# PNA column loop: a block's 50 count products in four parts paced by column groups, deviation products of the block in hand ahead of them

**Trace summary.** The page is one execution under the profiler, slowest core; times in us unless marked ns, Lnnn a source line. Parts: engine busy times, 40 slices in busy tenths (PEclk is TensorE's granted clock), DMA queues, the critical chain, the costliest instruction groups (busy, mean ns, idle before and its releaser), DMA issues.

```text
span 3330.9 us, 50270 instructions
## 1 busy us (share of the span) xinstructions
PE 2387.4 (72%) x11894; PEld 1349.2 (41%) x11895; DVE 2180.6 (65%) x6836; ACT 673.1 (20%) x1443; POOL 1276.9 (38%) x1321
## 2 busy tenths in 40 slices
PE   7988869988795989666555667665567676666672
PEld 3433335564463655433333444333334433333341
DVE  8888767647426244766666767666667576666775
ACT  0235551241203010300000133000111330000112
POOL 4000000000200000577777506777774077777730
PEclk9999989999797989877787869777778688777885
DMA  3122337526451634555666306665552066656511
GB/s 129 59 98 98 138 145 251 199 94 224 153 191 40 200 126 138 182 192 194 194 194 197 119 5 206 195 197 192 191 192 89 19 211 199 202 194 194 192 53 39
DMA packets 151694, 510.13 MB, mean 153 GB/s; under 512 B 32178, under 2 KB 51280, under 8 KB 150720
## 3 DMA queue, kind: packets, MB, share of 16 engines
q1 hardware_dynamic: 94254, 348.65, 29.8%
q0 software_dynamic: 43536, 93.43, 10.8%
q10 hardware_dynamic: 13826, 67.12, 5.0%
HBM read 278.95 MB, written 230.13 MB: 153 GB/s over the span
## 4 chain that ended last, share of the span: by engine, by line
PE 30%; DVE 24%; issue 16%; POOL 13%; DMA 10%; ACT 3%; DVEq 3%; ACTq 0%; POOLq 0%
POOL rows_g L634 13%; PE psum L1552 10%; DMA rows_g<-a_dram,idx_now 9%; PE psum L1499 8%; DVE run L816 4%; DVE run L1083 3%; DVE run L1080 2%; PE psum L1772 2%; PE psum L1508 1%; PE psum L1753 1%; DMA at_part<-part_now 1%; PE psum L1791 1%; PE psum L1787 1%; DVE var_tmp L1026 1%; DVE onehot_key L745 1%
## 5 line engine op out<-in xcount | busy, mean ns | idle before, releaser
L634 POOL DMA_INDIRECT rows_g<-a_dram,idx_now x1173 | 1141.9, 974 | 1056.0 <-DMA a_dram<-g 699.4
L1552 PE MATMUL psum<-hs,slab 128*128 128x384 bf16 x6600 | 1161.3, 337 | 87.3 <-DVE hs L798 56.3
L1552 PEld LDWEIGHTS psum<-hs,slab 128*128 128x128 bf16 x6600 | 667.4, 101 | 605.0 <-issue 209.4
L1080 DVE SCALAR_TENSOR_TENSOR run<-run,mask_pt,rows_g 128x128 f32<-128x128 f32 x1170 | 405.4, 347 | 379.1 <-DMA rows_g<-a_dram,idx_now 334.8
L1712 PE MATMUL psum<-identity,std_now 128*128 128x128 f32 x75 | 34.4, 458 | 525.8 <-ACT std_now L1399 525.8
L1083 DVE SCALAR_TENSOR_TENSOR run<-run,mask_pt,rows_g 128x128 f32<-128x128 f32 x1170 | 403.2, 345 | 0.0
L1499 PE MATMUL psum<-onehot_key,onehot_lane 128*128 128x512 bf16 (+1 forms) x1968 | 355.8, 337 | 42.9 <-issue 26.1
L745 DVE TENSOR_SCALAR onehot_key<-key_row,key_at 128x1600 bf16<-128x1600 f16 x492 | 309.4, 629 | 0.0
L1399 ACT ACTIVATE std_now<-var_now,eps 128x128 f32<-128x128 f32 x75 | 30.1, 401 | 1268.2 <-DVE var_now L1042 1268.2
L1499 PEld LDWEIGHTS psum<-onehot_key,onehot_lane 128*128 128x128 bf16 x1968 | 157.8, 99 | 223.6 <-DVE onehot_key L745 39.5
L1712 PEld LDWEIGHTS psum<-identity,std_now 128*128 128x128 f32 x75 | 13.4, 178 | 553.6 <-ACT std_now L1399 553.2
(11 more groups left out here) (304 smaller groups left out, 2842.2 us busy)
## 6 DMA issues: line engine op xcount, KB each, us to landing
slab<-at_part SPq DMA_DIRECT2D x200, 800.0 KB, 4.6
scan_dram<-run SPq DMA_DIRECT2D x291, 512.0 KB, 2.8
at_part<-part_now ACTq DMA_DIRECT2D x50, 800.0 KB, 3.7
sums_dram<-run ACTq DMA_DIRECT2D x43, 576.0 KB, 2.9
rows_g<-a_dram,idx_now POOLq DMA_INDIRECT x1173
rows_g<-in_attr SPq DMA_DIRECT2D x43, 148.5 KB
a_dram<-g SPq DMA_DIRECT2D x15, 320.0 KB, 2.5
agg<-sel_dram SPq DMA_DIRECT2D x3, 1600.0 KB, 8.3
```

What stands on the lines that cost most here:

```text
L634: nc.gpsimd.indirect_dma_start(rows_g[:, slot, j, :], None, a_dram, bass.IndirectOffsetOnAxis(ap=idx_now[:, slot, j:j + 1], axis=0)).then_ ...
L1080: V.scalar_tensor_tensor(at[:, 0:D], before[:, 0:D], mark, rows, ALU.add, ALU.max).then_inc(s_run, 1)
L1552: T_.matmul(ps[:, 0:3 * D], counts[:, k * P:(k + 1) * P], hs[:, k, at:at + 3, :].rearrange("p s f -> p (s f)"), start=(k == 0), stop=False ...
```

**Old kernel.**

- median of three runs: 3340.88 us (3340.07 to 3341.19)
- profiled execution, own time: 3332.72 us
- its span: 3330.9 us
- TensorE matmul busy: 2387.4 us (72%)
- VectorE busy: 2180.6 us (65%)
- GpSimd busy: 1276.9 us (38%)
- ScalarE busy: 673.1 us (20%)
- mean granted TensorE clock: 0.842 of full speed

**Reference program.**

```python
msg = jnp.concatenate([h[src], h[dst]], axis=-1) @ Mw.T + Mb
s1 = jax.ops.segment_sum(msg, dst, num_segments=N)
s2 = jax.ops.segment_sum(msg * msg, dst, num_segments=N)
mx = jax.ops.segment_max(msg, dst, num_segments=N)
mn = jax.ops.segment_min(msg, dst, num_segments=N)
mean = s1 / degc
var = jax.nn.relu(s2 / degc - mean * mean)
std = jnp.sqrt(var + STD_EPS)
agg = jnp.concatenate([mx, mn, std, var], axis=-1)
h_neigh = jnp.concatenate([agg, agg * (logd / DELTA), agg * (DELTA / logd)], axis=-1)
u = jnp.concatenate([h, h_neigh], axis=-1) @ Uw.T + Ub
```

**Change tried.**

`products_of` is split off from `count_products`. `block` issues the first 24 slices in four parts of six; ahead of each part, in every block but the first, it waits for the running scan (`s_run`, two steps per column, so 2 * Q = 8 per group) to have reached 4b-2, 4b-1, 4b and 4b+1 groups. The last slice follows the fourth part as before. In the loop `turn_var` and `var_products` of block b now stand ahead of the count products of block b+1.

```diff
+            def products_of(banks, ats, counts, ks):
                 for k in ks:
                     for ps, at in zip(banks, ats):
                         T_.matmul(ps[:, 0:3 * D], counts[:, k * P:(k + 1) * P], ...
 
+            def count_products(pe, banks, ats, counts, ks, flag, c, b, slot=0):
+                products_of(banks, ats, counts, ks)
                 with pe.If(flag > 0):
...
-                def block(b, slot, turn):
+                def block(b, slot, turn, paced=True):
+                    banks, ats, counts = [bank(2 + 2 * slot), bank(3 + 2 * slot)], (0, 3), slab[slot]
                     pe.wait_ge(s_slab[slot], 16 * turn + (16 * loads_before(l, slot) + 16))
                     pe.wait_ge(s_agg, b + (NB * (CALLS + l) + 2))
-                    count_products(pe, [bank(2 + 2 * slot), bank(3 + 2 * slot)], (0, 3), slab[slot],
-                                   range(NB - 1), flag, l + CALLS, b)
-
-                block(0, 0, 0)
+                    part = (NB - 1) // RING
+                    for c in range(RING):
+                        ks = range(part * c, part * c + part)
+                        if paced:
+                            pe.wait_ge(s_run, 2 * Q * RING * b + (2 * T * l + 2 * Q * (c - 2)))
+                        if c < RING - 1:
+                            products_of(banks, ats, counts, ks)
+                    count_products(pe, banks, ats, counts, ks, flag, l + CALLS, b)
+
+                block(0, 0, 0, False)
                 with pe.Fori(0, NB // 2) as turn_:
                     for half in range(2):
-                        block(2 * turn_ + (1 + half), 1 - half, turn_ + half)
                         turn_var(2 * turn_ + half)
                         var_products(2 * turn_ + half)
+                        block(2 * turn_ + (1 + half), 1 - half, turn_ + half)
```

More of the change, by code:

```diff
@@ L1547, in sums @@
                 return one
-            def count_products(pe, banks, ats, counts, ks, flag, c, b, slot=0):
+            def products_of(banks, ats, counts, ks):
                 for k in ks:
```

**Effect.** New time over old: 1.0046, so close to no change.

The changed kernel takes 3351.82 us (median of nine runs, 3350.80 to 3358.32) against 3338.57 us for the kernel before (ten runs, 3332.69 to 3341.19). The ratio is 1.0046, interval 1.0036 to 1.0056: slower by about 15 us (0.0046 * 3338.57); the medians lie 13.25 us apart. The profiled execution took 3350.87 us against 3332.72, its span 3349.1 us against 3330.9: 18.2 us apart. The profiled execution of the kernel before lies at the fast end of its ten runs.

A forecast was written before the change was run, and what follows sets the result against it. The prediction took GpSimd's gathers to bound the column loop and put the loss at the layers' ends: net 7.5 us per layer, three layers, 22.5 us, giving 3363 us, range 3351 to 3378.

The forecast's parts named there:

- The tail: Layer's end: block 23's reduction moves 6.7 us later, block 24's 8 us, and the layer's end with it; net 7.5 us per layer.
- half a microsecond given back: Carry products at a layer's end: a warmer TensorE gives back a little, leaving net 7.5 us of the 8 us.
- the forecast's own cycle of 15.5 to 17.2 us: Layer's end: block 24's reduction follows block 23's by this cycle, near 2524, plus 8 us.
- the strongest rival: Tail: TensorE, no longer idle before, runs last deviation and carry products near twice as fast, some 8 us per layer back: 3341 us; within 0.2%: 0.07.
- The loop: Column loop: the cycle still fits and gathers keep the pace; later slab load bunches the stores, 0 to 1 us per layer.
- The pacing waits: Column loop: four waits cost next to nothing; three ask for columns already behind the deviations in hand, the fourth one group more.

**Why the prediction was right.**

The forecast was slower, 3363 us in a range of 3351 to 3378, and the kernel took 3351.82. That is inside by 0.8 us, less than its runs scatter (3350.80 to 3358.32), so that it fell inside is luck; the direction and the cause are not. The cause was right, the tail's loss was put 1.6 us per layer too low, and a gain of the loop was not foreseen.

**The main cause, shown.** For each block of 128 nodes TensorE makes 50 count products (the sums over the block's edges), VectorE reduces them between its running scans over columns of 128 gathered edges, and TensorE turns and multiplies the result (the deviation products). The change took from TensorE the lead of one block that its count products had. In the middle of the column loop nobody notices: a block's 50 products end 4.1 us before VectorE reduces them (2490.63 against 2494.72). But VectorE does the reductions of the last two blocks behind two and three groups of columns, not four. There the order deviation turn, deviation products, 50 count products takes 16.2 to 17.2 us from one reduction to the next, where before, not waiting, it came to the next one after 9.3 and 14.3 to 15.6 us. So both reductions wait, 5.51 and 5.87 us in the second layer, and the last columns, the last store and the carry (a scan and 50 matmuls that close the loop) stand behind them. With the lead put back for these two blocks alone the kernel took 3331.4 us, 20 us less than the changed one and less than the kernel before (3340.0 us beside it); the old kernel with the late order in these two blocks alone took 3366.4 us. The tail lost 9.1 us per layer and the loop ahead of it gained 4.0: about 27 us less 12 is the 15 us measured.

**The tail, forecast at 8 us per layer less half a microsecond given back.** It was 9.1 us (from block 22's reduction to block 24's, 24.1 us before and 33.2 after), near the upper end of what the forecast's own cycle of 15.5 to 17.2 us gives for it (7.9 to 9.6 us). The half microsecond did not come back, and neither did the strongest rival, a tail in which a warm TensorE makes the loss good. After block 23's count products TensorE now sits idle 3.38 us until ScalarE has the root, and the granted clock in the deviation products that follow is 0.50, the lower of its two levels. The windows of the tail, for the kernel before with these products right behind count products (its columns: stretch, length, busy us and instructions of each engine, granted clock, DMA share, GB/s):

```profile
2508.20:2511.00 2.80, 1.81 (x7) 0.69 (x5) 0.56 (x3) 1.66 (x2) 2.19 (x3) 1.00 0.81 290
...
2526.50:2539.30 12.80, 12.72 (x50) 10.59 (x50) 8.69 (x24) 0.03 (x1) 9.75 (x11) 0.87 0.37 106
```

and for the changed kernel, behind the 3.38 us of idle time:

```profile
2514.20:2518.20 4.00, 3.43 (x7) 1.64 (x8) 4.00 (x17) 1.71 (x3) 3.24 (x3) 0.50 0.46 164
...
2538.50:2552.00 13.50, 13.50 (x50) 11.37 (x50) 8.43 (x23) 0.00 (x0) 10.15 (x12) 0.79 0.36 106
```

The second line of each is the carry products, at a granted clock of 0.87 before and 0.79 after. They took 12.74 us before; after, the window ends before they do, and the timeline has the whole:

```profile
2538.50 13.78 PE L1762 MATMUL psum<-carry,agg 128*128 128x256 f32 x50 [0.46 <-ACT carry L1413]
```

So they got no faster: in sum over the three layers 38.5 us before and 39.9 us after. The Trainium skill, page "TensorE: Matmul & The Clock Gate", section "Part 1: The HAM clock gate", says that the throttled clock is the default and that activity releases it; the trace agrees, with 1.00 right behind the count products and 0.50 after the idle time.

**The loop, forecast at 0 to 1 us per layer lost for the slab load and the stores behind it.** This step failed. Block 22's reduction came 4.0 us earlier after the loop's first column (455.8 us against 459.8), about 12 us over three layers, which is why the whole is 15 us and not 27. The forecast saw that the load of a slab (the count matrix of a block) now waits longer in SyncE's queue and that the stores behind it come in a bunch (landing in 6.8 us instead of 2.8), and counted only the harm. No harm shows: the kernel with the lead put back at the tail has stores landing in 6.7 us and is still faster than the kernel before. What it missed is that the load also moved against the gathers. In the kernel before VectorE waited for gathered columns 23 times in 380 us, up to 5.8 us, and in the last 270 us of these the ten waits of over 4 us each ended 6.5 to 8.1 us after a load was issued; in the changed kernel it waited 58 times, never over 2.5 us. About half of the 4.0 us is GpSimd's own pace: from the loop's first gather to the one ahead of block 22's reduction it took 467.2 us instead of 469.2. With nothing but the slab load moved behind two more stores the old kernel took 3333.2 us, ratio 0.9980, and block 22's reduction came at 456.0 us. So a gain of this size needs neither the new order on TensorE nor the pacing. That the load itself delays the gathers is the reading that fits, but it is not shown: whether it is the load or the stores that it moves was not separated, and in the changed kernel the same move undid half of the gain (457.9 us), which stays unexplained.

The Trainium skill, page "Trainium Kernel Development and Optimization", section "Key Constraints", says that transfers issued from SyncE, ScalarE and GpSimd run on the same 16 DMA engines and interleave. The waits above agree: moving one load in SyncE's queue changes how long VectorE waits for GpSimd's gathers.

**The pacing waits, forecast as next to free in the loop.** No cost of them shows. Without them the kernel took 3355.8 us, ratio 1.0049 to the kernel before, against 1.0046 with them, and the two tail waits were still there (5.95 and 6.18 us).

**What to carry to other kernels.**

Giving up a lead of one block costs where the consumer's spacing is shortest, not where it is typical: compare the producer's cycle (here 16 to 17 us) with every spacing of the consumer, the loop's 20 us and the tail's 9 and 14. Where a loop is re-ordered, peel the last turns and give them the old order; here that turned a loss of 15 us into a gain of 6. And when an instruction on one engine moves, follow the transfers that wait on it: here a load that moved along came with 4 us per layer gained in the loop, which the forecast had not counted.

**What the runs showed of the hardware that was not expected.**

After 9 us of dense products and then 3.38 us of idle time on TensorE, the granted clock of the next small products was 0.50: two deviation products took 1.65 us there, against 0.91 us at 1.00 where they followed the count products closely. What else of the activity before them bears on it was not separated. And with the stores bunched on one queue, and their landing time more than doubled (6.8 us against 2.8), the loop got no slower: the gathers beside them went from 968 to 960 ns of GpSimd's time in the mean and were waited for in shorter pieces (at most 2.5 us instead of 5.8).
